# A Runge-Kutta scan on one core: two scaled copies issued one stage group earlier, one wait and one wait pair thinned out, and two VectorE operations exchanged

### Which function is being tuned?

```python
def derivative(q, p, drive):                       # q, p: (16, 512); coupling: (512, 512)
    dq = q - q ** 3 / 3.0 - p + drive + tanh(q) @ coupling.T + bias
    dp = 0.08 * (q + 0.7 - 0.8 * p)
    return dq, dp

def rk4_step(q, p, drive):                         # DT = 0.01
    dq1, dp1 = derivative(q, p, drive)
    dq2, dp2 = derivative(q + 0.5 * DT * dq1, p + 0.5 * DT * dp1, drive)
    dq3, dp3 = derivative(q + 0.5 * DT * dq2, p + 0.5 * DT * dp2, drive)
    dq4, dp4 = derivative(q + DT * dq3, p + DT * dp3, drive)
    q = clip(q + DT / 6 * (dq1 + 2 * dq2 + 2 * dq3 + dq4), -20, 20)
    p = clip(p + DT / 6 * (dp1 + 2 * dp2 + 2 * dp3 + dp4), -20, 20)
    return q, p

q = p = cond                                       # (16, 512)
for step in range(256):                            # x: (16, 256, 512)
    q, p = rk4_step(q, p, x[:, step])
    out[:, step] = x[:, step] + q
```

### What was edited?

ScalarE makes `y_q` and `y_r` in stage 0, behind `e_r`, where it made them in stage 2; it makes `q1_v` in stage 2 ahead of `z`, from the copy `q1_c`, where it made it in stage 1 from `q_ps`. GpSimd adds `yi` ahead of `base2` and `eq`. On VectorE the clip waits for the second half of `q_raw` alone, `close_small` of stage 1 waits for `q1_c` ahead of the first half alone (it waited for `q1_v` ahead of both), and in stage 0 `base0_up` comes ahead of the cubic, so that `pre` waits last for the cubic.

```diff
@@ ScalarE, stage 0
                 scaled(t["m_r"], r0, -LAM).then_inc(m_r_ready, 1)
                 scaled(t["e_r"], r0, TWICE_R2[0] - 1.0).then_inc(e_r_ready, 1)
+                scaled(t["y_q"], q0_of(step), R_GAIN[1]).then_inc(y_q_ready, 1)
+                scaled(t["y_r"], r0, R_GAIN[0]).then_inc(y_r_ready, 1)
@@ ScalarE, stage 1
                 scaled(t["q1_m"], q_ps, TWICE_R2[2]).then_inc(q1_m_ready, 1)
                 scaled(t["q1_c"], q_ps, 1.0).then_inc(q1_c_ready, 1)
-                scaled(t["q1_v"], q_ps, R_GAIN[2]).then_inc(q1_v_ready, 1)
@@ ScalarE, stage 2
                 square(sq, q_ps)
+                act.wait_ge(q1_c_ready, step + 1)
+                scaled(t["q1_v"], t["q1_c"], R_GAIN[2]).then_inc(q1_v_ready, 1)
                 act.wait_ge(eq_ready, step + 1)
                 scaled(t["z"], t["eq"], THIRD).then_inc(z_ready, 1)
-                scaled(t["y_q"], q0_of(step), R_GAIN[1]).then_inc(y_q_ready, 1)
-                scaled(t["y_r"], r0, R_GAIN[0]).then_inc(y_r_ready, 1)
@@ GpSimd
                 pool.tensor_tensor(t["e3"], t["e2"], q0_of(step), ALU.subtract).then_inc(e3_ready, 1)
+                if step + 1 < T:
+                    pool.wait_ge(y_r_ready, m)
+                    add(t["yi"], t["y_q"], t["y_r"], yi_ready)
...
                 if step + 1 < T:
-                    pool.wait_ge(y_r_ready, m)
-                    add(t["yi"], t["y_q"], t["y_r"], yi_ready)
                     pool.wait_ge(yi_ready, m)
                     add(t["rz"], r0, t["yi"], rz_ready)
@@ VectorE
             def clip_q(step):
-                for h in range(2):
-                    dve.wait_ge(q_ready[h], K * step + 1)
+                dve.wait_ge(q_ready[1], K * step + 1)
...
             def prepare(n, k, step):
-                dve.wait_ge(base0_up_ready if k == 0 else a_ready, step + 1 if k == 0 else n + 1)
+                dve.wait_ge(a_ready, n + 1)
...
-                dve.wait_ge(a_ready if k == 0 else ready, n + 1 if k == 0 else step + 1)
+                dve.wait_ge(ready, step + 1)
...
             def close_small(n, k, step, h):
                 dve.wait_ge(rough_ready[h], n + 2)
-                if k == 1:
-                    dve.wait_ge(q1_v_ready, step + 1)
+                if k == 1 and h == 0:
+                    dve.wait_ge(q1_c_ready, step + 1)
...
-                    cubic(n, k, step)
                     if k == 0:
                         first_base(step)
+                    cubic(n, k, step)
```

### What did one profiled run look like?

One profiled execution on the slowest core, in us unless ns is written; L12 is line 12 of the kernel. 1 busy time (PEld: TensorE's weight loads), 2 busy tenths in 40 slices (PEclk: granted clock), 3 DMA queues, 4 the chain that ended last, 5 costly groups with the idle time before them and its releaser, 6 DMA issues.

```text
span 1649.1 us, 93755 instructions
## 1 busy us (share of the span) xinstructions
PE 1211.1 (73%) x33045; PEld 1035.4 (63%) x33045; DVE 1443.7 (88%) x11685; ACT 1098.1 (67%) x7553; POOL 1024.9 (62%) x3331
## 2 busy tenths in 40 slices
PE   4777777777777777777777777777777777777775
PEld 3666666666666666666666666666666666666665
DVE  7888888888888888888888888888888888888887
ACT  3666666666666666666666666666666666666665
POOL 2666666666666666666666666666666666666664
DMA  1000000000000000000000000000000000000000
GB/s 47 4 16 16 17 12 8 16 16 16 16 4 16 16 17 16 9 11 17 16 16 16 4 16 17 16 17 6 14 16 16 16 16 4 16 16 17 10 5 14
DMA packets 9745, 23.85 MB, mean 14 GB/s; under 512 B 548, under 2 KB 552, under 8 KB 9272
## 3 DMA queue, kind: packets, MB, share of 16 engines
q1 hardware_dynamic: 9272, 17.86, 4.1%
HBM read 9.47 MB, written 8.39 MB: 11 GB/s over the span
## 4 chain that ended last, share of the span: by engine, by line
DVE 67%; ACT 19%; issue 13%; DVEq 0%; DMA 0%; POOL 0%; PE 0%; POOLq 0%
DVE rough L492 14%; ACT t_hilo L302 14%; DVE t_hilo L459 13%; DVE pre L482 12%; DVE tf_ps L474 5%; DVE q_all L454 4%; DVE base_up L465 4%; ACT tf_ps L305 4%; DVE q_raw L500 4%; DVE v L486 3%; DVE y_nat L509 2%; DVE t_lo_top L459 2%; DVE q_ps L500 2%; ACT hd L290 0%; ACT q_m L297 0%
## 5 line engine op out<-in xcount | busy, mean ns | idle before, releaser
L242 PE MATMUL g_ps<-t_hilo,w_lo 128*128 128x16 f16 x12288 | 553.3, 175 | 194.4 <-ACT t_hilo L302 185.2
L302 ACT ACTIVATE t_hilo<-rough 128x32 f16<-128x32 f32 x2048 | 369.7, 226 | 431.5 <-DVE rough L492 414.3
L242 PEld LDWEIGHTS g_ps<-t_hilo,w_lo 128*128 128x128 f16 x12288 | 452.6, 105 | 273.0 <-ACT t_hilo L302 266.1
L247 PE MATMUL g_ps<-t_hilo,w_hi 128*128 128x32 f16 x12288 | 506.4, 189 | 1.8 <-DVE t_lo_top L459 0.9
L247 PEld LDWEIGHTS g_ps<-t_hilo,w_hi 128*128 128x128 f16 x12288 | 410.1, 105 | 20.7 <-DVE t_lo_top L459 2.0
L242 PE MATMUL g_ps_odd<-t_hilo,w_lo 128*128 128x16 f16 x4096 | 252.5, 177 | 217.6 <-ACT t_hilo L302 210.8
L459 DVE CUSTOM_DVE_ANT_1 t_hilo<-tf_ps,t_hilo 128x32 f16<-128x32 f32 x2048 | 308.2, 188 | 101.2 <-ACT tf_ps L305 42.5
L242 PEld LDWEIGHTS g_ps_odd<-t_hilo,w_lo 128*128 128x128 f16 x4096 | 188.8, 106 | 294.3 <-ACT t_hilo L302 294.3
L492 DVE SCALAR_TENSOR_TENSOR rough<-g_ps,pre 128x32 f32<-128x32 f32 x1536 | 253.9, 187 | 10.8 <-issue 1.4
L305 ACT ACTIVATE tf_ps<-q_ps 128x32 f32<-128x32 f32 x1536 | 210.9, 182 | 1.9 <-DVE q_ps L500 1.4
L500 DVE SCALAR_TENSOR_TENSOR q_ps<-g_ps,rough 128x32 f32<-128x32 f32 x1280 | 207.6, 195 | 1.1 <-issue 0.8
(11 more groups left out here) (81 smaller groups left out, 2276.6 us busy)
## 6 DMA issues: line engine op xcount, KB each, us to landing
x_nat<-in_x SPq DMA_DIRECT2D x32, 256.0 KB
out<-y_nat SPq DMA_DIRECT2D x32, 256.0 KB
c_nat<-in_L_cond_coupling SPq DMA_DIRECT2D x1, 1024.0 KB, 5.7
cond_nat<-in_cond SPq DMA_DIRECT2D x1, 32.0 KB, 5.4
bias_nat<-in_L_cond_bias SPq DMA_DIRECT2D x1, 2.0 KB
```

The costliest lines, as they stand in the source:

```text
L242: return pe.matmul(g_ps(n, j // HJ)[:, j % HJ, 1, :], w_lo[:, k, j * P:(j + 1) * P], t_hilo[n % 2][:, k, 0, :], start=(j % HJ == 0 and k = ...
L247: return pe.matmul(g_ps(n, j // HJ)[:, j % HJ, :, :], w_hi[:, k, j * P:(j + 1) * P], t_hilo[n % 2][:, k, :, :], start=False, stop=(k == J ...
L302: act.activation(t_hi(n, h), half(rough, h), ACT.Tanh, scale=one_over_s).then_inc(th_ready[h], 1)
```

### How long did it take before?

| what | before |
|---|---|
| time, median of 3 | 1653.35 us (1652.22 to 1653.44) |
| the profiled execution's own time | 1651.08 us |
| its span | 1649.1 us |
| VectorE (DVE) busy | 1443.7 us, 88% |
| TensorE (PE) busy | 1211.1 us, 73% |
| ScalarE (ACT) busy | 1098.1 us, 67% |
| GpSimd (POOL) busy | 1024.9 us, 62% |
| chain that ended last | DVE 67%, ACT 19%, issue 13% |

### What did the forecast say?

The prediction took one serial chain of 1024 stages, mostly on VectorE, to bound the kernel. It summed 1653 - 13 (clip) - 3 (x steps) + 3 (v waiting for q1_v) = 1640 us, range 1627 to 1653.

### Did it help?

Faster: a run takes 2.7% less time than it did.

The change took the kernel from 1653.38 us (1652.22 to 1653.44) to 1608.13 us (1607.27 to 1608.33), medians of runs side by side: 45.3 us less, a ratio of 0.9727 with a 95% interval of 0.971 to 0.9744.

A forecast was written before the change was run, and what follows sets the result against it.

The forecast's parts named there:

- the clip's two waits: Head of stage 0: waiting for one half of q_raw instead of both gives 10 to 15 us over 255 steps.
- one wait less: At the clip: the single wait gives back 0.04 to 0.06 us per step of a 0.10 to 0.11 us gap.
- The exchange of `base_up` and the cubic: VectorE, stage 0: gives nothing by itself; base_up, 0.27 us, placed first holds the cubic back by about as much.
- Moving the sum `yi` earlier: GpSimd: the sum comes earlier, but VectorE was not waiting for it; no gain was counted.
- The steps that take in x: Stage 1 of 31 steps: one copy less ahead of the tanh gives perhaps 0.1 us each, 3 us together.
- the feared loss: Stage 2: v needs q1_v just as it ends, a tie losing 0 to 0.02 us per step, up to 5 us.

The follow-up runs named there:

- e0: Not a run: a tile in SBUF that `base_up` reads together with `q_all`; GpSimd's sum `base0` reads it too.

### Why the time fell by 45 us and not by 13

**The main cause is the clip's two waits, and the forecast had the right place with about half the size.** The clip, at the head of each step, waits for both halves of `q_raw`, and the forecast took 0.04 to 0.06 us per step, 10 to 15 us, as what one wait less would give back. With that edit alone in the kernel before, the time fell from 1650.45 us to 1628.25, by 22.2 us; the idle time ahead of the clip fell from 0.118 us to 0.035. The mis-sized term was this gap: it closed by 0.083 us, down to what `pre` has behind the instruction that it waits for (8.5/238 = 0.036 us). The forecast's own figures gave more than it took: a gap of 0.10 to 0.11 us, less the 0.02 to 0.03 that it gave to a single wait, leaves 0.07 to 0.09 us, 18 to 23 us in all, and it had no reason for stopping short of that.

The forecast's reason, one wait less, was off too, for it isn't the count of waits that costs. With both kept and only their order swapped, so that the one met last was written first, the kernel took 1630.02 us, 20.4 less than 1650.45. The trace records the wait that VectorE's queue handles by itself. Before, it is the one written last, for the second half, and it is met 0.04 us behind the end of the second closing; the clip starts 0.055 us (median) behind this record. With the order swapped the queue's wait is the one for the first half, met 0.06 us ahead of that end, and the clip starts 0.035 us behind the end. So the wait written last holds up the queue ahead of the instruction, and the clip was taken up only after its last input had come; that the other wait travels with the instruction is the reading that fits. The Trainium skill, Perfetto Trace Analysis, Per-engine timelines, has a VectorE instruction pushed into a wait queue, after which the sequencer is ready for the next, while an instruction of the sequencer alone waits on the sequencer itself. The two runs agree with this.

**The exchange of `base_up` and the cubic was called worthless, and this step failed.** The argument was that a `base_up` of 0.27 us placed first holds the cubic back by what it no longer costs at the end. That took its 0.27 us as belonging to the operation. It belonged to its neighbour: GpSimd had begun a sum of the same two tiles 0.13 us earlier. Exchanged, both start together, `base_up` takes 0.220 us, and GpSimd's sum pays with 0.388 us for 0.320, off the chain. The exchange alone gave 10.2 us (1650.45 to 1640.29). With VectorE's order left as it was and GpSimd's sum moved behind another one, `base_up` took 0.216 us, the sum 0.317, and the time fell by 12.2 us, from 1650.45 us to 1638.26. So the overlap is the cause, and the order only one way to win it. The Trainium skill, SBUF — State Buffer, Who interferes with whom, says that a VectorE instruction with two SBUF inputs contends with a GpSimd instruction that reads SBUF. Here the trace agrees: `base_up` reads `q_all` and `e0`, both in SBUF, and whichever of the two engines came second took 0.05 to 0.07 us more. The same page of the Trainium skill, Summary: rules for kernel authors, has the second one to issue blocked until the first finishes. The trace of the kernel before bears out the tie between them: in all 240 steps in which a GpSimd sum was under way when `base_up` started, `base_up` ended 0.08 us behind the end of that sum, whether it had started 0.13 us behind it (238 steps, 0.27 us long) or 0.02 to 0.04 us (2 steps, 0.38 and 0.36 us long). As 0.08 us is less than the 0.22 that it takes undisturbed, part of its time still overlaps the sum in the record. Shared tiles aren't needed for it: in those 2 steps the sum was `lz`, of two other tiles, and in the 14 steps in which `lz` started up to 0.04 us behind `base_up`, it took some 0.38 us and not 0.32.

**Moving the sum `yi` earlier was said to give nothing, since VectorE wasn't waiting for it; this step failed as well.** The sum `rv`, into which `yi` goes on GpSimd, feeds VectorE's `r_new` in stage 3, and the list of waits had 0.8 us for `r_new` behind `rv` in the whole run. But `rv` ended at 832.91 and `r_new` started at 832.93, 0.20 us behind the start of the cubic ahead of it, where an operation that waits for nothing follows by 0.14; in the median step `r_new` started 0.03 us behind the end of `rv`. The cubic was still being written until 832.96, so that VectorE had no idle time there: what was lost was the overlap of one instruction with the next. `y_q`, `y_r` and `yi` alone, moved, gave 4.5 us (1652.33 to 1647.83), less than the 0.07 us per step of `r_new` itself, as the second half of the closing came only 0.03 us earlier.

**No price was put on the wait of the small closings in stage 1, and by the traces it was worth some 3 us.** Before, these (`close_small`, which makes the finer state `q_ps`) waited for `q1_v` as well as for their `rough`, with the wait for `q1_v` written last. In the median `q1_v` ended 0.02 us ahead of the end of the first `rough`, and the closing started 0.085 us behind that end. The queue's wait for `q1_v` is recorded in between, 0.04 us behind the end of `q1_v`, as at the clip. With the wait for `q1_c`, which ends well ahead, the closing started 0.058 us behind. With all the copies moved the median step is 0.013 us shorter than with `y_q`, `y_r` and `yi` alone, 3.3 us in 255 steps. No run had the changed waits of stage 1 by themselves, so this share is read from the traces.

**The steps that take in x gave less than the forecast had, and the feared loss did not come.** The forecast had 3 us from one copy less ahead of tanh in stage 1, 0.1 us in each of 31 steps. In the trace tanh there starts 0.23 us behind `rough` and no longer 0.30, and the median step of this kind lost the 0.05 us that it took above the others, 1.4 to 1.7 us in all. The loss of up to 5 us by `v` waiting for `q1_v` was at most 0.01 us per step. All the copies together gave 9.0 us (1652.33 to 1643.30), where the forecast had them at zero.

The three parts measured alone, 22.2, 10.2 and 9.0 us, make 41.4 of the 45.3 us; their ratios multiply to 0.9865 x 0.9938 x 0.9944 = 0.9749, beside 0.9727 (0.971 to 0.9744) for the whole. In the median step they add up: from clip to clip it fell from 6.247 to 6.089 us, by 0.158 us, and with each part alone by 0.084, 0.043 and 0.031. What the whole gained beyond the sum of its parts, 0.2%, is of the size of the intervals, and stays open.

### What carries over to other kernels?

In a chain of short instructions, look at the gap ahead of every instruction that carries two waits, and write first the wait that is met last, so that the one written last has long been met; if the later semaphore implies the earlier one, drop the earlier. Read an operation's duration beside what the neighbouring engine does at that moment, above all for VectorE operations with two SBUF inputs beside GpSimd ones, before taking it as its price. And compare the distance between starts with that of the same pair elsewhere: an input that comes while the engine still finishes its last instruction costs time that no list of idle time shows.

### What did the runs show of the hardware that was not expected?

- The order in which two semaphore waits are written changed a gap on VectorE from 0.118 us to 0.038 us, 20.4 us of 1650.45 in 255 steps.
- `base_up` and a GpSimd sum, each reading two tiles in SBUF, slow the one that comes second: 0.271 for 0.216 us on VectorE, 0.388 for 0.317 us on GpSimd. The tiles need not be the same ones: with `lz` it was 0.36 to 0.38 us on VectorE and some 0.38 us on GpSimd.
- When a GpSimd sum was under way as `base_up` started, `base_up` ended 0.08 us behind the end of that sum, in all 240 such steps.
- `rv`, ready 0.03 us ahead of `r_new`'s start (median), with VectorE's last instruction not yet ended, delayed that start by 0.06 to 0.07 us with no idle time in the profile.
